# Second layer of an expert block interleaved in quarters with the next block's first layer

**Trace summary.** The page is one execution under the profiler, slowest core; times in us unless marked ns, Lnnn a source line. Parts: engine busy times, 40 slices in busy tenths (PEclk is TensorE's granted clock), DMA queues, the critical chain, the costliest instruction groups (busy, mean ns, idle before and its releaser), DMA issues.

```text
span 1825.4 us, 41821 instructions; the slowest of 8 cores (1745.9 to 1825.4 us)
## 1 busy us (share of the span) xinstructions
PE 1433.5 (79%) x13373; PEld 899.5 (49%) x13373; DVE 822.9 (45%) x2099; ACT 873.2 (48%) x1621; POOL 247.4 (14%) x299
## 2 busy tenths in 40 slices
PE   4899857777776888888888888505979989998578
PEld 2344334454554555555565565403565555556243
DVE  3232235566676787889798898330001000000001
ACT  3233346776786676678687786202132222123011
POOL 4100000000000000000000000252523333333211
PEclk9999857888899899999999999657989999999789
DMA  9416177788999998899887886999556661899991
GB/s 197 94 47 202 43 154 203 221 250 242 299 286 277 290 318 267 284 307 263 264 260 247 251 251 197 167 199 192 108 104 136 113 142 38 168 180 179 189 217 70
DMA packets 205186, 361.29 MB, mean 198 GB/s; under 512 B 44367, under 2 KB 93535, under 8 KB 198834
## 3 DMA queue, kind: packets, MB, share of 16 engines
q1 hardware_dynamic: 165538, 260.88, 47.3%
q0 software_dynamic: 39440, 97.74, 28.7%
HBM read 419.08 MB, written 147.07 MB: 310 GB/s over the span
## 4 chain that ended last, share of the span: by engine, by line
PE 54%; DMA 15%; issue 12%; DVE 8%; ACT 6%; another core or an unknown queue 2%; POOL 1%; SPq 1%; DVEq 1%; ACTq 0%; POOLq 0%
PE ps_s L1089 13%; PE ps_t L926 8%; PE ps_t L1054 6%; PE ps_y L1054 6%; DMA bm<-p_sb 5%; PE ps_s L950 5%; PE ps_s L1009 4%; PE ps_s L971 4%; DVE s_sb L779 4%; DMA w_sb<-w 3%; PE ps_s L945 3%; PE ps_y L994 2%; DMA rs<-prv_sb 2%; DMA wqkv_sb<-w_attn 2%; DVE pt_sb L697 2%
## 5 line engine op out<-in xcount | busy, mean ns | idle before, releaser
L637 ACT CAST prv_sb<-ps_s 128x512 bf16<-128x512 f32 (+3 forms) x448 | 239.6, 541 | 212.5 <-PE ps_s L966 164.4
L648 ACT ACTIVATE p_sb<-s_sb,mx_sb 128x128 bf16<-128x128 f32 (+15 forms) x256 | 309.8, 1210 | 30.1 <-DMA bm<-p_sb 14.7
L685 ACT ACTIVATE hT_sb<-ps_s,b_sb 128x256 bf16<-128x256 f32 x240 | 98.5, 473 | 406.7 <-PE ps_s L1089 344.9
L1089 PE MATMUL ps_s<-xb_sb,w_sb 128*128 128x256 bf16 x1920 | 242.5, 288 | 51.5 <-issue 33.6
L697 DVE COPY pt_sb<-ps_t 128x1024 bf16<-128x1024 bf16 (+7 forms) x427 | 252.6, 593 | 58.1 <-PE ps_t L926 33.7
L971 PE MATMUL ps_s<-k_sb,q_sb 64*128 64x512 bf16 (+3 forms) x640 | 235.0, 368 | 53.3 <-DVE mx_sb L779 51.1
L779 DVE CUSTOM_DVE_ANT_0 s_sb<-ps_s,rel_sb,mx_sb 128x512 f32<-128x512 f32 (+3 forms) x384 | 247.8, 645 | 38.5 <-DVE mx_sb L779 27.4
L926 PE MATMUL ps_t<-eye_sb,p_sb 128*128 128x128 bf16 x2176 | 197.2, 228 | 69.8 <-ACT pt_sb L697 34.8
L1089 PEld LDWEIGHTS ps_s<-xb_sb,w_sb 128*128 128x128 bf16 x1920 | 195.3, 103 | 97.9 <-issue 66.9
L906 DVE SCALAR_TENSOR_TENSOR xg_sb<-ps_t,meta_sb,xg_sb 128x512 f32<-128x512 f32 x30 | 22.5, 751 | 468.5 <-PE ps_t L1056 306.1
L926 PEld LDWEIGHTS ps_t<-eye_sb,p_sb 128*128 128x128 bf16 x2176 | 131.5, 100 | 169.7 <-issue 169.5
(11 more groups left out here) (132 smaller groups left out, 1436.5 us busy)
## 6 DMA issues: line engine op xcount, KB each, us to landing
rs<-prv_sb SPq DMA_DIRECT2D x72, 512.0 KB, 5.8
bt_sb<-bm SPq DMA_DIRECT2D x72, 512.0 KB, 7.8
rel_sb<-rs SPq DMA_DIRECT2D x64, 576.0 KB, 6.6
bm<-p_sb SPq DMA_DIRECT2D x64, 576.0 KB, 6.6
w_sb<-w POOLq DMA_DIRECT2D x64, 256.0 KB
xt_sb<-x SPq DMA_DIRECT2D x30, 512.0 KB, 8.4
x_spill<-xt_sb SPq DMA_DIRECT2D x16, 512.0 KB, 6.9
xs<-fill_sb SPq DMA_DIRECT2D x30, 260.0 KB, 4.3
```

What stands on the lines that cost most here:

```text
L637: act.copy(prv(u, a, e), ps_s[k][:, 0:e - a]).then_inc(s_free[k], 1)
L648: act.activation(pw(u, 0, n), s_sb[:, u % 2 * T:u % 2 * T + n], AF.Exp, bias=neg_max(u, last), scale=-1.0, accum_out=sums(u)).then_inc(s_e ...
L685: act.activation(hT(n, m), hbank(n, m), AF.Relu, bias=b1_sb[:, steps[n] * 16 + m:steps[n] * 16 + m + 1]).then_inc(s_relu, 1)
L1089: ins = pe.matmul(hbank(n, m), w1(q, kk, kk + 1)[:, m * 128:(m + 1) * 128], xb(n)[:, kk * 256:(kk + 1) * 256], start=(kk == 0), stop=(kk = ...
```

**Starting point.**

- median of 3 runs: 1830.63 us (1824.36 to 1835.04)
- profiled execution: 1826.95 us, span of its slowest core (core 1) 1825.4 us
- spans of the 8 cores: 1745.9 to 1825.4 us
- PE busy: 1433.5 us (79%)
- ACT, DVE busy: 873.2 us (48%), 822.9 us (45%)
- GpSimd's DMA queue: 97.74 MB, 28.7% of 16 engines' span

**Computes.**

```python
probs = jax.nn.softmax(tokens @ Wr + br, axis=-1)          # 8 experts
expert = jnp.argmax(probs, axis=-1)
max_prob = jnp.take_along_axis(probs, expert[:, None], axis=-1)
h = jax.nn.relu(jnp.einsum('td,edh->teh', tokens, W1) + b1[None])   # 1024 -> 2048
y = jnp.einsum('teh,ehd->ted', h, W2) + b2[None]                    # 2048 -> 1024
out = jnp.take_along_axis(y, expert[:, None, None], axis=1)[:, 0, :]
return (out * max_prob).reshape(x.shape)
```

**Change tried.** The second layer is split into a function for one quarter. From step 3 on, quarters 0, 1 and 2 of step n-1's second layer stand behind tiles 3, 7 and 11 of step n's first layer; quarter 3 stays behind `rows(n + 1)`. Steps 0 to 2 and the last second layer are as before.

```diff
+            def second_part(n, part):
+                q = n % 2
+                half, dc = divmod(part, 2)
+                if part == 0:
+                    if n < 2:
+                        first_loaded(2 * n + 1)
+                    else:
+                        pe.wait_ge(s_w2[q], 16 * WP * (n // 2))
+                    pe.wait_ge(s_relu, 16 * n + 16)
+                if n >= 1:
+                    pe.wait_ge(s_ev, 4 * (n - 1) + part + 1)
+                for m in range(16):
+                    pe.matmul(ps_o[part], hT(n, m)[:, half * 128:(half + 1) * 128],
+                              w2(q, m, m + 1)[:, dc * 512:(dc + 1) * 512], start=(m == 0), stop=False)
+                pe.matmul(ps_o[part], onehot(n), bias_sb[:, dc * 512:(dc + 1) * 512],
+                          start=False, stop=True).then_inc(s_o, 1)
+
             def second(n):
...
+                for part in range(4):
+                    second_part(n, part)
...
                     ins.then_inc(s_h, 1)
+
+                    if n >= 3 and m % 4 == 3 and m < 15:
+                        second_part(n - 1, m // 4)
                 if n + 1 < NB:
                     rows(n + 1)
                 if n >= 3:
-                    second(n - 1)
+                    second_part(n - 1, 3)
             second(NB - 1)
```

**Effect.** New time over old: 1.0131, so slower.

The kernel became slower: 1857.43 us (median of 4, 1853.42 to 1857.92) beside 1832.84 us (median of 4, 1824.36 to 1838.55), ratio 1.0131, 95% interval 1.0077 to 1.0185. Some executions of any kernel are disturbed and run several per cent long; they are left out of every ratio in this document, but not of the medians and spans.

What follows compares the result with a forecast made beforehand. TensorE was taken to bound the expert stage until about 1590 us, then weight transfers. Removing 35 us of gaps less two 11.6 us delays gave about -12 us; forecast 1820 us, 8 in 10 between 1800 and 1846.

Steps and rivals of the forecast that it cites:

- instructions that come too slowly: First layer: TensorE starves in a run of 128 short matmuls; runs of 32 and 17 should remove most gaps.
- The gaps' fixed place: Gaps always begin some 64 to 82 matmuls into a first layer, with slower matmuls behind: 167 ns instead of 120.
- a second layer never starves: Second layer: with half as many matmuls per us, it was said to have no such gaps.
- 35 us of gaps: Expert stage up to 1584.85 us: about 35 us of TensorE gaps can go.
- the step without gaps at 31.9 us: One unhindered expert step, 15.42 + 0.89 + 4 x 3.9 us, against 35.7 us each over eight steps.
- core 1 stays the slowest: The sum of gains and delays was made on the slowest core of the profile before, taken to set the end.
- about 12 us off: End of the slowest core with all gaps gone: -35 + 11.6 + 11.6 us; with two thirds gone, unchanged.
- The two delays of 11.6 us: First-layer weight slot free three quarters later; first layer at 1727.01 us stopped after four tiles: 11.6 us lost each.
- the new order frees time: Expert stage: breaking the first layer's run should shorten steps by most of their gaps, up to about 35 us altogether.
- The way to the other side: Instructions short on average, gaps only spread, both delays remain: 1853 us; slower by over 0.5% was given 0.28.

**Why the prediction was wrong.**

The prediction was 1820 us, a gain from taking away gaps: idle time of TensorE in each step for which the profile shows no wait. The kernel took 1857.43 us beside 1832.84. The main cause of the slowdown is on GpSimd, not on TensorE. Moving three quarters of the second layer ahead made the end of the first layer and the end of the second come within about 5 us of each other. GpSimd waits for these two events to ask for weights, so its 12 indirect DMAs of a step, until then a series of 4 and one of 8, became one of 12, 15 us long. On one die, such a series ends in some 7 us in which TensorE trickles and ScalarE and VectorE start late on work that is ready. A step there went to 39.4 us, where it had been 35.7 us with the shorter gaps of before (core 1) and is 30.4 us without any. Two runs show it from both sides. With the changed order kept and only the rows out and the residual (the scatters and gathers of rows) set apart from the weights, the kernel took 1.0015 (0.9958 to 1.0073) of the time before, where the change itself took 1.0158 (1.0088 to 1.0228) on the same chip. With TensorE's order of before and all 12 DMAs put in one series, the kernel took 1.028 (1.0037 to 1.0522).

- **The step that failed: that the gaps come from a long run of short matmuls, "instructions that come too slowly", so that breaking the run takes most of them away.** The order broke the run, yet on core 5 four steps of the changed kernel took 39.4 us each. On the other side, in the kernel before that same core ran all 128 short matmuls in 14.08 us without a gap. The gaps' fixed place, 64 to 82 matmuls into a first layer, was right as a reading. It is a count of matmuls, but it starts with GpSimd's series, which starts with the first layer: from there to the gap the median is 72 matmuls (7.9 us) in the kernel before and 68 (11.5 us) in the changed one. So the mixed order did reach the gap later, but the series went from 10 to 15 us and still outlasted it. That a second layer never starves was misread: in the kernel before, core 1 has 2.4 us of such gaps in a second layer at 1319.60 us, behind a series of 12. The Trainium skill (Runtime: NRT & Kernel Launch, Instruction fetch mechanics) says that an engine fetches its next block of instructions while it executes the current one, and that crossing a block boundary is "mostly hidden". The traces fit that: on core 5 of the changed kernel a single instruction packet, of 0.01 MB, moved between 1414 and 1436 us, a stretch with a gap in it. What holds back TensorE's next instructions during a series, no run shows.
- **That 35 us of gaps come off the time.** In the order before, with GpSimd's requests in series of 4 and 2, the gaps went (0.6 us left on the slowest core), and the kernel took 0.9925 (0.9864 to 0.9986) of the time before, where the unchanged kernel measured again took 0.9944 (0.9887 to 1.0001). Most of these gaps were slack in front of waits for weights. The sum also put the step without gaps at 31.9 us, from a first layer that ran right behind a wait; it is 30.38 us, so the eight steps that were read had lost 42.5 us and not 30.
- **That core 1 stays the slowest.** Its sum was right in sign: about 12 us off was forecast if all gaps went, and in the changed kernel's profile it had no gaps and ended 31.5 us earlier. But it had lost its gaps because in that execution the other die had them. A sum for the slowest core of one profile misses what another core can become. Core 5, 39 us behind core 1 before, ended at 1856.4 us.
- **The two delays of 11.6 us (later slots, first layers held up).** They are there. On core 1 the waits of TensorE for weights between 1370 and 1760 us went from 30.7 us (16.5 + 14.2) to 60.4 us (57.8 + 2.6), and three waits of 8 to 14 us became three of about 20 us. Part of that is time that the gaps had hidden. Neither of the two kernels with the changed order and hardly any gaps gained: they took 1.0041 (0.9974 to 1.0107) with series of 4, 4, 2 and 2, and the 1.0015 above.
- **That the new order frees time.** It doesn't by itself: without gaps a step is 30.38 us in the old order and in the new.
- **The way to the other side** was given as gaps that only spread, 1853 us. The time came near it, 1857.43 us, by another way, which is luck.

Two things stay open: why a series of indirect DMAs holds back the other engines, and why on one die only. No run left only the rows out or only the residual behind the weights, and none shows which shared part is at its limit.

**What to carry to other kernels.**

When an order on one engine changes, list who waits for its events, and lay the new times of those events on the engine that issues transfers: two requests that were half a step apart may now come as one burst. A gap at a fixed place in the program also stands at a fixed distance from whatever else begins there; measure that distance in time and in instructions, in places where the two differ, and look for a core that runs the same instructions without the gap before blaming the engine that idles. And read all cores: a forecast made on the slowest one holds only while it stays the slowest.

**What the runs showed of the hardware that was not expected.**

GpSimd issues these indirect DMAs every 1.27 us (1.00 us and 0.27 us between). On the cores of one die, TensorE did some 70 matmuls after a series began (medians of 72 and 68 in the two kernels, though these took 7.9 and 11.5 us), and if the series was still running it then trickled until 1 to 4 us after the series' end. Behind 12 of them TensorE, ScalarE and VectorE were all held for some 7 us (VectorE started 7.5 us after the quarter that it evicts was done). Eight weight requests alone in a series, 4 of them and then 4, left 2.4 us of gaps on the slowest core in 390 us, in the changed order. In the kernel before with all 12 in a series, one core lost 73.7 us to gaps in the same stretch, and a core of the other die 0.2 us by the same line.
